# Both attentions and the norms of a four-layer block rebuilt, and the idle matmuls behind the first scores taken out

**Trace summary.** The page is one execution under the profiler, slowest core; times in us unless marked ns, Lnnn a source line. Parts: engine busy times, 40 slices in busy tenths (PEclk is TensorE's granted clock), DMA queues, the critical chain, the costliest instruction groups (busy, mean ns, idle before and its releaser), DMA issues.

```text
span 77.9 us, 1567 instructions; the slowest of 8 cores (77.3 to 77.9 us)
## 1 busy us (share of the span) xinstructions
PE 63.9 (82%) x579; PEld 38.3 (49%) x579; DVE 52.4 (67%) x148; ACT 34.0 (44%) x89; POOL 17.6 (23%) x44
## 2 busy tenths in 40 slices
PE   3998497989999999999699785678798999919340
PEld 2342222645344654768465674566386855707220
DVE  5533999988033563799987999779835993693340
ACT  0095700496734775627637728311675057010100
POOL 1033660000000234203000957250300000400740
PEclk9999999999999999999999999999999999999995
DMA  1933912899999977000000000000000000000012
GB/s 13 225 84 53 311 56 101 189 191 181 152 158 221 110 208 300 11 8 4 0 0 0 0 0 0 0 8 0 0 0 0 8 0 0 0 0 0 4 48 86
DMA packets 2167, 5.32 MB, mean 68 GB/s; under 512 B 368, under 2 KB 880, under 8 KB 2160
## 3 DMA queue, kind: packets, MB, share of 16 engines
q1 hardware_dynamic: 1728, 3.65, 18.0%
q0 software_dynamic: 432, 1.57, 12.0%
HBM read 6.54 MB, written 0.26 MB: 87 GB/s over the span
## 4 chain that ended last, share of the span: by engine, by line
issue 54%; PE 19%; POOL 11%; DVE 8%; ACT 3%; POOLq 1%; DVEq 0%; ACTq 0%
DVE h_tok L680 3%; PE gen L953 3%; PE up L1005 2%; PE gen L1025 2%; PE gen L842 2%; PE gen L1019 2%; POOL rstdP L296 1%; POOL rstdF L296 1%; PE gen L837 1%; POOL w L346 1%; PE gen L988 1%; PE sc L842 1%; PE sc L1005 1%; POOL x_ob L329 1%; POOL veF L292 1%
## 5 line engine op out<-in xcount | busy, mean ns | idle before, releaser
L849 PE MATMUL sc<-idle 128*128 128x512 bf16 (+1 forms) x17 | 6.0, 484 | 2.6 <-DVE nmax L601 1.4
L601 DVE TENSOR_REDUCE nmax<-sc 128x2 f32<-128x512 f32 x12 | 7.4, 679 | 0.3 <-PE sc L892 0.3
L892 PE MATMUL sc<-k_pair,xnP 32*128 32x512 f32 x24 | 5.7, 635 | 0.0
L712 DVE TENSOR_REDUCE nmax<-sc 128x4 f32<-128x512 f32 x6 | 3.8, 683 | 2.1 <-PE sc L1055 1.7
L849 PEld LDWEIGHTS sc<-idle 128*128 128x128 bf16 x17 | 2.0, 121 | 5.9 <-DVE nmax L601 2.4
L292 POOL TENSOR_SCALAR veM<-mvM 128x1 f32<-128x1 f32 x2 | 0.4, 190 | 19.7 <-DVE mvM L550 19.7
L434 ACT ACTIVATE probs<-sc 128x512 f32<-128x512 f32 x6 | 3.3, 606 | 3.2 <-PE sc L939 3.2
L953 PE MATMUL gen<-probs,val 128*32 128x256 f32 x64 | 4.3, 385 | 0.1
L928 PE MATMUL up<-q_pair,xc 32*128 32x512 f32 x12 | 4.2, 637 | 0.0
L292 POOL TENSOR_SCALAR veF<-mvF 128x1 f32<-128x1 f32 x2 | 0.7, 350 | 15.6 <-DVE mvF L550 15.6
L842 PE MATMUL sc<-kvw,ctxT 128*128 128x256 f32 x16 | 4.0, 386 | 0.0
(11 more groups left out here) (187 smaller groups left out, 167.1 us busy)
## 6 DMA issues: line engine op xcount, KB each, us to landing
w<-in_w POOLq DMA_DIRECT2D x3, 512.0 KB, 12.4
rows<-in_rows SPq DMA_DIRECT2D x1, 768.0 KB, 7.1
qof<-in_qof SPq DMA_DIRECT2D x1, 768.0 KB, 9.2
xc<-in_xc SPq DMA_DIRECT2D x2, 256.0 KB, 3.6
kvw<-in_kvw SPq DMA_DIRECT2D x1, 512.0 KB, 3.8
small<-in_small SPq DMA_DIRECT2D x1, 264.0 KB, 4.1
rows<-in_rows SPq DMA_DIRECT2D x1, 256.0 KB, 7.6
out_y<-probs SPq DMA_DIRECT2D x2, 128.0 KB, 2.0
```

The source lines that it names most:

```text
L601: V.tensor_reduce(nmax0[b][:, j, PAIR * g:PAIR * g + PAIR], score_banks[b][j][g][:, :].rearrange("m (p n) -> m p n", p=PAIR), AX.X, ALU.ma ...
L712: V.tensor_reduce(nmax1[b][:, 4 * r:4 * r + 4], second_banks[b][r][:, :].rearrange("p (h n) -> p h n", h=4), AX.X, ALU.max, negate=True).t ...
L849: mm(out[:, 0:columns], idle[:, 0:128], idle[:, 0:columns], start=True, stop=True)
L892: mm(score_banks[b][j][g][:, :], pair_rows(xn["P"][b], g)[:, j * 128:(j + 1) * 128], pair_rows(k_pair[b], g)[:, :, :].rearrange("r p n -> ...
```

**Timings so far.**

| what | before |
|---|---|
| time, median of 2 runs | 80.0 us (79.78 to 80.22) |
| the profiled execution's own time | 79.66 us |
| its span (cores 77.3 to 77.9) | 77.9 us |
| granted TensorE clock, mean of the slowest core | 0.988 |
| busy: PE, DVE, ACT, POOL | 63.9, 52.4, 34.0, 17.6 us |
| idle matmuls, in the whole execution | 27 |

**Reference program.**

```python
# x, ctx: (16, 128, 256) f32; every layer is a residual around a layer norm without weights
x = x + xattn0(layernorm(x), ctx, ctx)     # 8 heads; q, k, v are (rows, columns) matrices, no weights
x = x + moe(layernorm(x))                  # 8 experts, top 2, hidden 128, bf16, and a shared expert in f32
x = x + xattn1(layernorm(x), ctx)          # 16 heads of 16, below
x = x + layernorm(x) @ (weight * scale[:, None]).T + bias

def xattn0(q, k, v):                       # heads are blocks of 16 rows of the 128 rows
    qk = einsum('bdm,bdn->bmn', q.reshape(b*8, 16, 256), k.reshape(b*8, 16, 256)) / 4
    return einsum('bmn,bcn->bcm', softmax(qk), v.reshape(b*8, 16, 256)).reshape(b, 128, 256)

def xattn1(x, ctx):                        # all 128 context rows are image rows
    q = rms_norm(x @ q_w.T + q_b) * norm_q_w
    k = rms_norm(ctx @ k_img_w.T + k_img_b) * norm_k_img_w
    v = ctx @ v_img_w.T + v_img_b
    p = softmax(einsum('bqhd,bkhd->bhqk', q, k) / 4)
    return einsum('bhqk,bkhd->bqhd', p, v).reshape(b, 128, 256) @ o_w.T + o_b
```

**Patch.** First attention: x and context are loaded apart, constants by ScalarE's queue, the identity is made on GpSimd. The maxima are split, transposed and used for each query half by itself, and the second scores, exponentials and value sums go by query half; they read the paired keys, so that paired queries fall away. Loads: w1 first, then query, output and last weights, then key and value weights. Third layer: key and value projections of a batch are one matmul group, placed behind the experts' first products. The norms' centring goes into the weights (from each output's weights their mean over the 256 inputs, made by a matmul against 1/256, is subtracted), so x itself is transposed. The keys are scaled by their rms and, with the norm weights, copied as pairs by ScalarE; the maxima come from unscaled queries and are scaled when they are split. The denominators have banks of their own and are inverted in halves. No idle matmul is left behind `score_pair(0, 0, 3)`.

```diff
--- before.py
+++ after.py
...
-        score_banks = ((sc, (gen[0], gen[1], up[0], up[1])), (sc, sc))
-        again_banks = (((gen[0], gen[1], up[0], up[1]),) * 2, (sc, (up[0], up[1], sc[0], sc[1])))
-        turned_banks = (up[1], up[0])
+        score_banks = ((sc, (up[0], up[1], gen[0], gen[1])), (sc, (up[0], up[1], gen[0], up[0])))
+        again_banks = ((sc, (up[0], up[1], gen[0], gen[1])), (sc, (sc[0], up[1], gen[0], up[0])))
+        exp_order = (((0, 1, 2, 3), (3, 0, 1, 2)), ((0, 1, 2, 3), (2, 3, 1, 0)))
+        turned_banks = ((gen[1], sc[3]), (gen[0], sc[3]))
 
         first_banks, third_banks = (up[0], sc[2]), (up[1], sc[3])
-        key_banks = (sc[2], sc[3])
-        ctx_banks = (gen[0], up[1])
         kv_banks = (sc[0], sc[1])
-        query_banks = ((gen[0], up[1]), (gen[1], sc[3]))
+        value_banks = ((gen[0], gen[0]), (gen[1], sc[2]))
...
-            sp.dma_start(xc[0][:, :, :], io["xc"][0]).then_inc(loaded[0], 16)
-            sp.dma_start(consts[:, :], io["consts"]).then_inc(c_in, 16)
-            sp.dma_start(xc[1][:, :, :], io["xc"][1]).then_inc(loaded[1], 16)
-            sp.wait_ge(loaded[1], 16)
-            sp.dma_start(kvw[:, :, :], io["kvw"]).then_inc(kv_in, 16)
+            for b in range(B):
+                sp.dma_start(xc[b][:, 0, :], io["xc"][b, :, 0, :]).then_inc(loaded[b], 16)
+                sp.dma_start(xc[b][:, 1, :], io["xc"][b, :, 1, :]).then_inc(ctx_loaded[b], 16)
+            sp.wait_ge(ctx_loaded[1], 16)
             sp.dma_start(small[:, :, :], io["small"]).then_inc(small_in, 16)
             sp.dma_start(ebias[:, :], io["e_b"].to_broadcast([128, E])).then_inc(small_in, 16)
+            sp.wait_ge(w1_cast, 16)
+            sp.dma_start(qof[:, :, :, :], io["qof"]).then_inc(qof_in, 16)
+            sp.dma_start(kvw[:, :, :], io["kvw"]).then_inc(kv_in, 16)
             load_rows(K_B, Q_B, kv_rows_in)
...
-            def query_weights():
-                pool.wait_ge(rows_in, 16)
-                P.tensor_tensor(wqk[:, :], rows[:, Q_W, :], rows[:, K_W, :], ALU.mult).then_inc(wqk_made, 1)
+            def key_weights():
+                pool.wait_ge(c_in, 16)
+                P.tensor_tensor(wqk[:, :], consts[:, W_Q:W_Q + C], consts[:, W_K:W_K + C], ALU.mult).then_inc(wqk_made, 1)
+                pool.wait_ge(wqk_made, 1)
+                P.tensor_tensor(wqk_pair[:, :, :], wqk[:, :].unsqueeze(2).to_broadcast([128, C, PAIR]),
+                                consts[:, ODD:ODD + PAIR].unsqueeze(1).to_broadcast([128, C, PAIR]), ALU.mult)\
+                    .then_inc(wqk_made, 1)
...
-            def pair_queries(b, p):
...
+            def turned(out, made, kept, b, first=0):
 
                 act.wait_ge(made, nth(made, b, 1))
-                copy(flat(out[b]), banks[b][:, 0:C * S]).then_inc(kept, 1)
+                copy(flat(out[b]), gen[b][:, first:first + C * S]).then_inc(kept, 1)
...
-            def keep_keys(b):
+            def pair_second_keys(b, c, p):
                 act.wait_ge(kT_out, nth(kT_out, b, 1))
-                copy(flat(kT[b]), kv_banks[b][:, 0:C * S]).then_inc(kT_kept, 1)
...
+                act.wait_ge(wqk_made, 2)
+                nc.scalar.activation(kT_pair[b][:, c, p, :], kv_banks[b][:, c * S:(c + 1) * S], ACT.Identity,
+                                     scale=wqk_pair[:, c, p:p + 1]).then_inc(kT_paired, 1)
...
-            def max0_rows(b):
...
+            def max0_rows(b, j):
+                act.wait_ge(nm0T_out, nth(nm0T_out, b, j + 1))
+                copy(nmax0_rows[b][:, j * 128:(j + 1) * 128], turned_max(b, j))\
+                    .then_inc(nm0_rows, 1)
+
+            def exp_first(b, j, g):
+                act.wait_ge(again0, nth_exp(b, j, g))
+                nc.scalar.activation(probs0[b][:, PAIR * g:PAIR * g + PAIR, :, j * 128:(j + 1) * 128],
+                                     again_banks[b][j][g][:, :].rearrange("n (p i m) -> n p i m", p=PAIR, i=C), ACT.Exp)\
                     .then_inc(exp0, 1)
 
-            def raw_first(b):
-                act.wait_ge(pv0, nth(pv0, b, 2))
-                copy(raw0[b][:, :], gen[b][:, :]).then_inc(raw0_kept, 1)
+            def raw_first(b, j):
+                act.wait_ge(pv0, nth(pv0, b, j + 1))
+                copy(raw0[b][:, j * D:(j + 1) * D], gen[1][:, j * D:(j + 1) * D]).then_inc(raw0_kept, 1)
...
-            def ln_center(s, b):
...
-            def diagonal(rrms, diag, ready, done, b):
-                dve.wait_ge(ready, nth(ready, b, 1))
-                V.tensor_scalar(diag[b][:, :], ident, rrms[b][:, :], None, ALU.mult).then_inc(done, 1)
+            def scale_keys(b):
+                dve.wait_ge(k_rrms, nth(k_rrms, b, 1))
+                V.tensor_scalar(k_scaled[b][:, :], k_tok[b][:, :], rrms_k[b][:, :], None, ALU.mult).then_inc(k_scaled_done, 1)
+
+            def scale_queries(b):
+                dve.wait_ge(q_rrms, nth(q_rrms, b, 1))
+                V.tensor_scalar(q_scaled[b][:, :], q_tok[b][:, :], rrms_q[b][:, :], None, ALU.mult).then_inc(q_scaled_done, 1)
+
+            def center_queries():
+                dve.wait_ge(qof_in, 16)
+                dve.wait_ge(qw_mean, 1)
+                V.tensor_tensor(qw[:, :, :], qof[:, 0, :, :], sc[0][:, 0:D].unsqueeze(1).to_broadcast([128, C, D]),
+                                ALU.subtract).then_inc(qw_made, 1)
+
+            def center_last():
+                dve.wait_ge(fw_mean, 1)
+                V.tensor_tensor(fw[:, :, :], f_scaled[:, :, :], sc[1][:, 0:D].unsqueeze(1).to_broadcast([128, C, D]),
+                                ALU.subtract).then_inc(fw_made, 1)
...
-            def max0_split(b):
+            def max0_split(b, j):
                 dve.wait_ge(zeroed0, 2 * B)
-                dve.wait_ge(max0, nth(max0, b))
...
+                dve.wait_ge(max0, nth_first(b, j, GROUPS - 1))
+                exact = nmax0[b][:, j, :].rearrange("m (g p) -> m g p", g=GROUPS)
+                parts = nmax0_parts[b][:, j, :].rearrange("m (g r) -> m g r", g=GROUPS)
+                V.tensor_copy(parts[:, :, 0:2 * PAIR:2], exact).then_inc(nm0, 1)
+                dve.wait_ge(nm0, nth(nm0, b, 2 * j + 1))
+                V.tensor_tensor(parts[:, :, 1:2 * PAIR:2], exact, parts[:, :, 0:2 * PAIR:2],
                                 ALU.subtract).then_inc(nm0, 1)
-
...
-            def q1_weigh(b):
...
-            def divide_second(b):
...
+                V.scalar_tensor_tensor(parts[:, :, 1:8:2], own, rrms_q[b][:, :], parts[:, :, 0:8:2], ALU.mult,
+                                       ALU.subtract).then_inc(nm1, 1)
+
+            def invert_second(b, c):
+                dve.wait_ge(den1, nth(den1, b, c + 1))
+                V.reciprocal(rec1[b][:, c * S:(c + 1) * S], up[c][:, 0:S]).then_inc(rec1_done, 1)
+
+            def divide_second(b, c):
+                dve.wait_ge(pv1, nth(pv1, b, c + 1 if b else 2))
+                dve.wait_ge(rec1_done, nth(rec1_done, b, c + 1))
+                V.tensor_tensor(att1T[b][:, c, :], value_banks[b][c][:, c * S:(c + 1) * S], rec1[b][:, c * S:(c + 1) * S],
+                                ALU.mult).then_inc(att1T_kept, 1)
...
             ln_moments('P', loaded[1], 16, 1)
-            ln_apply('P', 1)
             max_first(0, 0, 0)
             max_first(0, 0, 1)
             max_first(0, 0, 2)
             max_first(0, 0, 3)
+            max0_split(0, 0)
+            ln_apply('P', 1)
             max_first(0, 1, 0)
             max_first(0, 1, 1)
             max_first(0, 1, 2)
             max_first(0, 1, 3)
-            max0_split(0)
+            max0_split(0, 1)
             max_first(1, 0, 0)
             max_first(1, 0, 1)
             max_first(1, 0, 2)
             max_first(1, 0, 3)
+            max0_split(1, 0)
             max_first(1, 1, 0)
             max_first(1, 1, 1)
             max_first(1, 1, 2)
             max_first(1, 1, 3)
-            max0_split(1)
-            raw_first(0)
+            max0_split(1, 1)
             divide_first(0)
...
-            divide_second(0)
+            invert_second(0, 0)
+            invert_second(0, 1)
+            divide_second(0, 0)
+            divide_second(0, 1)
             add_second(0)
             ln_moments('F', x3_done, nth(x3_done, 0), 0)
-            ln_center('F', 0)
-            divide_second(1)
+            invert_second(1, 0)
+            divide_second(1, 0)
+            invert_second(1, 1)
+            divide_second(1, 1)
             add_second(1)
             ln_moments('F', x3_done, nth(x3_done, 1), 1)
-            ln_center('F', 1)
             add_last(0)
             add_last(1)
...
+            def mean_queries():
+                pe.wait_ge(qof_in, 16)
+                pe.wait_ge(mean_set, 1)
+                pe.wait_ge(exp0, nth_exp(1, 1, 0))
                 for c in range(C):
-                    last = mm(kv_banks[b][:, c * S:(c + 1) * S], tok[b][:, c * S:(c + 1) * S], diag[b][:, :],
-                              start=True, stop=True)
-                last.then_inc(done, 1)
```

(258 more changed lines are left out.)

416 lines of the change are left out of this document (176 added, 240 removed).

**Estimate beforehand.** VectorE was taken to bound the first attention (sixteen row maxima) and the experts. Savings of 3 to 4, 1 to 1.5 and about 3 us were summed as 8 us at most, less 1.5 us, giving 73.5 us, range 70.8 to 77.8.

**Effect.** Faster: a run takes 5.0% less time than it did.

The new kernel takes 75.84 us (median, 75.4 to 78.73) against 79.73 us of the kernel before on the same chips: 0.950 of its time, 95% interval 0.947 to 0.954, or 3.9 us less. In the slowest of its eleven executions (78.73 us) one core ran at a mean granted clock of 0.943; the other ten lie between 75.4 and 76.49 us. The profiled execution's own time is 76.49 us.

A forecast was written before the change was run, and what follows sets the result against it.

The forecast's parts named there:

- 8 us at most: Whole kernel: the forecast's sum of savings from first attention, second scores and tail, before 1.5 us was taken off.
- the tail: After the last value sums: halved reciprocals, centring off the path and earlier bias additions save about 3 us.
- the first attention would bring the experts 3 to 4 us forward: First attention: maxima from about 6 us, exponentials from about 10.5, so the expert stage begins 3 to 4 us sooner.
- ScalarE's 10 us of exponentials: First attention: sixteen exponentials of 0.6 us were said to need 10 us.
- taking out the idle matmuls frees little, and the clock holds: Later idle matmuls: removal frees little, and TensorE mostly keeps its full clock.
- an empty microsecond late in the kernel: Evidence given for the clock holding: TensorE kept its full clock through 0.45 busy and then an empty microsecond.
- The chance of one in four: Chance that TensorE's clock falls to the lower level somewhere and gives back 2 to 4 us.
- the second attention, 1 to 1.5 us from dropping the diagonal, the weighting and the pairing: Second scores: no longer waiting for a diagonal, a weighting and a pairing, they come 1 to 1.5 us sooner.
- The reciprocal: Tail: halves of the 1.76 us reciprocal run beside matmuls, saving 1 to 1.3 us.
- Centring: Tail: centring before the last transpose, and statistics, leave the path, saving about 1 us.
- The earlier bias additions: Tail: both bias additions, 1.41 us behind the last rsqrt, come earlier, saving 0.7 us.
- The allowance of 1.5 us: Whole kernel: 1.5 us taken off the gain for new order stalls and eight scaled key copies on ScalarE.

**Why the prediction held, and which of its steps did not.**

The prediction was 73.5 us with a range of 70.8 to 77.8 us; 75.84 us lies inside it, at 60% of the forecast gain. Its largest step, 3 to 4 us from the first attention, gave nothing, and it is luck that the range held all the same: it reached 4.3 us above the forecast, and a term of 0.9 us that the sum did not have stood in for part of what was missing. The terms themselves (3 to 4, 1 to 1.5 and 3 us) add up to as much as 8.5 us, not to "8 us at most".

**The main cause.** The kernel is 3.9 us faster by the second attention (2.1 us) and the tail (1.95 us). For the tail this was tried: with the halved reciprocals, the centring and the bias additions put back in their old order the kernel took 77.08 us, 1.2 us more than with them; the remaining 0.7 us come from sums in banks of their own and a shorter way to the output product, read from the traces alone. For the second attention it is read from the traces only and was not undone. There, from the expert sum of the second batch to its scores, it takes 6.5 us and not 8.6 us: 0.9 us less until the queries are made (49.56 to 53.93 us before, 50.75 to 54.20 us after, on the slowest cores), as x itself is transposed and not its centred copy, and 1.2 us less from there to the scores (58.18 us before, 57.24 us after), as no product with a diagonal and no pairing of queries stands between. The experts kept their length (18.2 us before, 18.5 us after). The missing idle matmuls are no part of the gain: with them taken out of the old kernel, on three cores that kept their clock there, these two stretches took 8.6 and 9.7 us as before.

**Missed: the first attention would bring the experts 3 to 4 us forward.** The start of it came in part: the first exponential moved from 15.45 to 12.0 us (about 10.5 was forecast), and the query weights landed in time (at 23.4 to 24.6 us, for a product at 27.4 us or later). The prediction then took VectorE's maxima and ScalarE's 10 us of exponentials as what the stage needs, and never counted TensorE's work. That was the step that failed: from the first exponential of the first batch to that of the second TensorE is busy for 10.06 of 10.12 us on the fastest core, VectorE for 6.55 and ScalarE for 5.42. The lead was given back before the second batch's exponentials, in two parts.

- TensorE's own work and its order, on every core: the first exponentials of the two batches lay 7.1 us apart before and at least 10.1 us apart now. TensorE is busy 4.96 of the 5 us from 15 to 20 us on the slowest core, and VectorE waits 1.45 us for two scores that stand behind the first batch's additions. Moving two scores forward alone lengthened this interval by 1.2 us. With 1.08 us of the first batch's value sums and two more scores moved behind the second scores on top of that, it fell by 1.7 us, to 9.6 us, but the experts started no sooner, as they need those sums too. An order that keeps the lead was not found.
- A stop of TensorE inside a group of 32 products, on five of the eight cores, for which no semaphore accounts. TensorE's program grew from 579 to 755 matmuls, and a transfer of 16 KB of instructions began anywhere between 18.1 and 21.0 us, while weight loads kept the DMA engines busy (a share of 1.02 from 18 to 20 us); the stops ended 1.4 to 1.6 us behind it. Beyond the 10.1 us the cores lost 0 to 2.1 us, 0.9 us on the median core, and the slowest core is the metric. With the loads held back from 14 to 19.6 us the transfer began at 15.3 to 16.2 us on all cores, and the stop was gone on all of them. The same program then took 85.37 us. Most of that was one wait: the gate's first product stood 7.3 us for the shared expert's second weights, which it does not read and which share a semaphore with its inputs. The same loads with a semaphore of their own, or in another order, were not tried. The Trainium skill, "Runtime: NRT & Kernel Launch", section "Instruction fetch mechanics", says that instructions come in 16 KiB blocks over the sequencer's own DMA queue, which the trace shows, and that the cost of crossing a block boundary is mostly hidden, which it was not here (up to 1.65 us).

**Right, but for a thin reason: taking out the idle matmuls frees little, and the clock holds.** It held on all cores of the profiled execution until the work ended, and in ten of eleven executions the time shows no fall. The prediction argued from an empty microsecond late in the kernel at which the clock stayed up. That argument does not carry: with the same idle matmuls taken out of the old kernel, the time rose by 5.5 us, to 85.24 us, and all eight cores fell to half clock for a while, six of them in the first attention (on core 1 from about 12 to 22 us) and two only after 56 us. So the clock was a real risk, and what keeps it up in the new order is not shown: TensorE's busy time from 10 to 12 us does not tell the cores that fell from those that did not (1.14 us on one that fell, 1.04 and 1.13 us on two that kept it). With two of the new kernel's scores moved, some core fell in each of four executions. The chance of one in four that was given to a fall was no exaggeration for an order like this one. The Trainium skill, "TensorE: Matmul & The Clock Gate", Part 1, puts it so that the throttled state is the default and activity releases it. The runs agree in that taking work away let the clock fall, but activity alone did not release it at once: with two scores moved, one core stayed at half clock for 13.7 us with TensorE busy for 13.22 of the 14 us.

**Right: the second attention, 1 to 1.5 us from dropping the diagonal, the weighting and the pairing.** From the queries to the scores it is 1.1 us less for the first batch (4.9 to 3.8 us) and 1.2 us for the second (4.25 to 3.04 us). TensorE no longer waits for the queries there: the first batch's scores follow the experts' last products at once, the second batch's the additions of the maxima. What the sum did not have is the 0.9 us that the second batch gains because its x is transposed without being centred first.

**Mis-sized: the tail.** Forecast at 3 us, it gave 1.95 us. The reciprocal was to save 1 to 1.3 us; up to the last x it is 0.9 us, of which the halving and its order are 0.2 us (what the old order cost when it was put back) and the sums' own banks and the shorter way to the output product the rest. Centring was put at about 1 us, and behind the last x it is 1.1 us: the transposes start 0.06 us after x and not 1.1 us. The earlier bias additions were put at 0.7 us and give nothing that can be seen: before, they ended at 74.85 us and TensorE's last product at 74.88 us, so the last addition had to wait for that product anyway; now it waits for it alone (1.04 us idle ahead of it).

**The allowance of 1.5 us** for order stalls was too small. What the first attention gave back was all of its lead of 3.45 us by the experts' first product.

**What to carry to other kernels.**

A stage that starts earlier is worth only what the next in-order engine lets through: add up each engine's work in the stage, TensorE's too, and follow the lead to the first instruction of the next stage, along each engine's own order, before it is counted. Ask of every idle matmul whether the old order needed it, and of every rebuild whether TensorE still has work while VectorE takes the maxima; try the old order without them as well. When a rebuild splits matmuls and so adds a third to TensorE's program, look for the instruction transfers in the DMA queues and keep the large loads away from them, without delaying what the next stage reads. A load that is moved back takes with it everybody who waits on its semaphore, so give a load that is needed later a semaphore of its own.

**What the runs showed of the hardware.**

A 16 KB instruction transfer took 0.9 to 1.5 us in the new kernel, but its start moved by 3 to 6 us with the weight loads (15.3 to 16.2 us without them, 18.1 to 21.0 us with them), and TensorE stood still for up to 1.65 us inside a group without waits. Where it stood still, it went on 1.3 to 1.6 us after the transfer had ended.

TensorE's clock can fall in the middle of a kernel on one core alone and stay low for long while TensorE is busy all the time: 15.1 to 28.8 us at half clock on core 6 with two scores moved, at a cost of 5 to 6 us against its seven neighbours (79.5 us against 73.4 to 74.5 us).
